# A graph network's setup in another order: sorting test first, zeros of the sent tables after its row numbers

**Profiler page.** How to read it: one execution, slowest core, us unless ns; L and a number is a source line. 1 busy time by engine, 2 the same in 40 slices (tenths; PEclk the granted TensorE clock), 3 DMA queues, 4 the chain that set the end, 5 groups by cost and what they waited for, 6 DMA issues and landing times. The chain is left out here.

```text
span 4058.5 us, 87182 instructions
## 1 busy us (share of the span) xinstructions
PE 2616.5 (64%) x27690; PEld 2068.2 (51%) x27690; DVE 2774.1 (68%) x6543; ACT 1309.7 (32%) x2946; POOL 2813.3 (69%) x2423
## 2 busy tenths in 40 slices
PE   0677676777777775888856777775767777233332
PEld 0455555555555554666645555554555555233332
DVE  2455555455555555556648888886999998688887
ACT  0233333332333332454434444442333333111111
POOL 0577777777777774776767777664777775777775
PEclk9777777777777776999987888777888899555555
DMA  6566666666666665677743444444777775233222
GB/s 274 137 135 130 132 134 136 132 133 130 138 126 134 136 132 95 145 161 162 158 106 99 111 106 110 102 102 126 191 193 190 190 194 164 64 72 72 67 71 58
DMA packets 1022870, 532.46 MB, mean 131 GB/s; under 512 B 720786, under 2 KB 947549, under 8 KB 1021174
## 3 DMA queue, kind: packets, MB, share of 16 engines
q1 hardware_dynamic: 909622, 422.02, 40.8%
q0 software_dynamic: 111456, 83.89, 14.2%
q10 hardware_dynamic: 1728, 25.76, 1.5%
HBM read 318.17 MB, written 213.26 MB: 131 GB/s over the span
## 5 line engine op out<-in xcount | busy, mean ns | idle before, releaser
L2481 POOL DMA_INDIRECT sent_sum<-x_all,m_scat_idx x392 | 644.1, 1643 | 271.2 <-DMA sent_sum<-x_all,m_scat_idx 143.6
L3257 POOL DMA_INDIRECT f_h_rows<-h_t,f_index x441 | 497.8, 1129 | 187.9 <-issue 123.6
L2996 POOL DMA_INDIRECT f_rows<-y_t,f_index x441 | 451.5, 1024 | 179.6 <-issue 122.5
L3516 POOL DMA_INDIRECT f_rows<-z_t,f_index x441 | 440.4, 999 | 167.1 <-issue 132.0
L2469 POOL DMA_INDIRECT x_all<-in_x,m_idx x392 | 425.4, 1085 | 138.3 <-issue 118.8
L552 PE MATMUL bank<-f_rows,f_S 128*128 128x64 bf16 x1127 | 179.7, 238 | 405.1 <-DVE f_third L2245 384.6
L552 PE MATMUL bank<-f_third,f_S 128*128 128x64 bf16 x3381 | 437.6, 217 | 0.0
L552 PE MATMUL bank<-f_rest,f_S 128*128 128x64 bf16 x3381 | 437.3, 218 | 0.0
L2792 DVE TENSOR_TENSOR x_all<-bank,m_r_parts 128x512 f32<-128x512 f32 x147 | 82.0, 558 | 476.0 <-ACT m_r_parts L2639 476.0
L552 PEld LDWEIGHTS bank<-f_third,f_S 128*128 128x128 bf16 x3381 | 374.6, 114 | 0.0
L552 PEld LDWEIGHTS bank<-f_rest,f_S 128*128 128x128 bf16 x3381 | 373.3, 114 | 0.5
(11 more groups left out here) (293 smaller groups left out, 7808.4 us busy)
## 6 DMA issues: line engine op xcount, KB each, us to landing
f_w_rows<-w_t SPq DMA_DIRECT2D x49, 576.0 KB
sent_sum<-x_all ACTq DMA_DIRECT2D x12, 2096.0 KB, 29.8
m_src_row<-in_src_lin SPq DMA_DIRECT2D x49, 512.0 KB
w_t<-x_all SPq DMA_DIRECT2D x49, 512.0 KB
f_own<-own_t SPq DMA_DIRECT2D x98, 256.0 KB, 2.7
h_t<-f_h_out SPq DMA_DIRECT2D x98, 256.0 KB
z_t<-f_z_out SPq DMA_DIRECT2D x98, 256.0 KB
m_in_parts<-parts_t SPq DMA_DIRECT2D x49, 432.0 KB, 4.3
```

The lines of the kernel that those rows point to most:

```text
L2481: pool.indirect_dma_start(sent_sum[k], bass.IndirectOffsetOnAxis(ap=scat_idx[e.h][:, t:t + 1], axis=0), rows_b[e.h][:, t, :], None, comput ...
L2996: pool.indirect_dma_start(in_rows[b.h][:, k, :], None, y1_t, bass.IndirectOffsetOnAxis(ap=sums.index[b.h][:, k:k + 1], axis=0)).then_inc(r ...
L3257: pool.indirect_dma_start(h24_rows[b.h][:, k, :], None, h24_t, bass.IndirectOffsetOnAxis(ap=sums.index[b.h][:, k:k + 1], axis=0)).then_inc ...
L3516: pool.indirect_dma_start(in_rows[b.h][:, k, :], None, z3_halves, bass.IndirectOffsetOnAxis(ap=sums.index[b.h][:, k:k + 1], axis=0)).then_ ...
```

**Old kernel.**

- time, median of 3 runs: 4056.0 us (4048.13 to 4064.06)
- the profiled execution: 4062.11 us, span 4058.5 us
- mean granted TensorE clock: 0.789 of full speed
- busy share of the span: PE, VectorE, ScalarE, GpSimd: 64%, 68%, 32%, 69%
- DMA over the span: 532.46 MB, mean 131 GB/s
- queue of the zeros (q10): 25.76 MB, 1728 packets

**Reference program.**

```python
src = src[_o]
dst = dst[_o]                      # _o = argsort(dst)
...
def _L0_gnn_ref(nodes, edges, senders, receivers, We1, be1, We2, be2, Wn1, bn1, Wn2, bn2):
    edge_in = jnp.concatenate([edges, nodes[senders], nodes[receivers]], axis=-1)
    e = jax.nn.relu(edge_in @ We1 + be1) @ We2 + be2
    sent_agg = jax.ops.segment_sum(e, senders, num_segments=N_NODES)
    recv_agg = jax.ops.segment_sum(e, receivers, num_segments=N_NODES)
    node_in = jnp.concatenate([nodes, sent_agg, recv_agg], axis=-1)
    n = jax.nn.relu(node_in @ Wn1 + bn1) @ Wn2 + bn2
    return nodes + n
...
x = _layernorm(x + _L0_gnn_ref(x, edge_attr_64, src, dst, ...), axis=-1)
x = _layernorm(x + _L1_gnn_ref(x, edge_index, edge_weight, L1_gnn_W, L1_gnn_b), axis=-1)
x = _layernorm(x + _L2_gnn_ref(x, edge_attr_16, ..., node_type_2, src, dst, edge_type_3), axis=-1)
x = _layernorm(x + _L3_gnn_ref(x, edge_weight, L3_gnn_W, L3_gnn_b, src, dst), axis=-1)
```

**Patch.** The two blocks become one. SyncE issues the loads of the sorting test at once. ScalarE issues the weight loads, waits until the row numbers are back, and then issues the zeros. GpSimd and VectorE do the small preparations (identity, the three memsets) ahead of the test's work; the scaling of `Wconv` and the transposes of `Wsign` move to the test's end on VectorE, with a bank of their own. One meeting of all engines falls away.

```diff
-            @block.sync
-            def _(sp):
-                for dst, src in loads:
-                    sp.dma_start(dst[:] if not isinstance(dst, bass.AP) else dst, src).then_inc(setup_load, 16)
-
-                sp.wait_ge(zeroed, 3)
-                for dst, src in late:
-                    sp.dma_start(dst, src).then_inc(late_load, 16)
-                sp.wait_ge(setup_load, 16 * len(loads))
-                sp.wait_ge(late_load, 16 * len(late))
...
-            @block.scalar
-            def _(act):
-                act.wait_ge(zeroed, 3)
-                for tab in sent_sum:
-                    clear(act, tab, cleared)
...
                 sp.wait_ge(s["back"], 48)
                 sp.wait_ge(s["flag"], 1)
                 sp.wait_ge(s["rel_stored"], 32)
+                sp.wait_ge(setup_load, 16 * len(loads))
+                sp.wait_ge(late_load, 16 * len(late))
+
+            @block.scalar
+            def _(act):
+                for dst, src in loads:
+                    act.dma_start(dst[:] if not isinstance(dst, bass.AP) else dst, src).then_inc(setup_load, 16)
+
+                act.wait_ge(s["zeroed"], 3)
+                for dst, src in late:
+                    act.dma_start(dst, src).then_inc(late_load, 16)
+                act.wait_ge(s["back"], 48)
+                for tab in sent_sum:
+                    clear(act, tab, cleared)
...
             @block.vector
             def _(dve):
+                dve.memset(W5[:], 0.0).then_inc(s["zeroed"], 1)
+                dve.memset(Wsign[:], 0.0).then_inc(s["zeroed"], 1)
+                dve.memset(zeros, 0.0).then_inc(s["zeroed"], 1)
                 links = Links(dve, s["link"], 0)
...
                 dve.tensor_copy(sorted_flag[:], flag[:, 0:1]).then_inc(s["flag"], 1)
+                dve.wait_ge(setup_load, 16 * len(loads))
+                dve.tensor_scalar(Wconv[:], Wconv[:], 1.0 - ALPHA, None, ALU.mult).then_inc(s["wsign_ready"], 1)
+                dve.wait_ge(s["zeroed"], 3)
+                dve.wait_ge(s["wsign_t"], 3)
+                dve.tensor_copy(Wsign[0:D, 0, :], bank[2][0:D, 0:3 * D]).then_inc(s["wsign_ready"], 1)
+                dve.tensor_copy(Wsign[D:2 * D, 1, :], bank[2][D:2 * D, 0:3 * D]).then_inc(s["wsign_ready"], 1)
```

More of the change, by code:

```diff
@@ L410, in build @@
             s = c.enter_context(phase_semaphores(nc, "fi_", (
-                "loaded", "iota", "tile", "gathered", "start", "stored", "back", "link", "bad", "total", "flag", "edges_loaded", "edges_rel", "rel_stored")))
+                "loaded", "iota", "tile", "gathered", "start", "stored", "back", "link", "bad", "total", "flag", "edges_loaded", "edges_rel", "rel_stored",
+                "zeroed", "wsign_ready", "wsign_t")))
             COLS = 4
@@ L434, in build @@
             flag = buf("flag", [1, 2])
+            Wsign_rows = buf("Wsign_rows", [D, 3, 2, D])
+            loads = [
+                (ew_all, io["ew_cols"]),
+                (We1a, io["We1"][0:P]), (We1b, io["We1"][P:P + D]), (We2, io["We2"]),
+                (Wn1a, io["Wn1"][0:P]), (Wn1b[0:D, :], io["Wn1"][D:2 * D]), (Wn1b[D:2 * D, :], io["Wn1"][P:P + D]), (Wn2, io["Wn2"]),
+                (be1, io["be1"].unsqueeze(1)), (bn1, io["bn1"].unsqueeze(1)),
+                (be2, io["be2"].unsqueeze(0).to_broadcast([P, D])),
+                (bn2, io["bn2"].unsqueeze(0).to_broadcast([P, D])),
+                (Wconv[0:D, :], io["W_conv"]), (Wconv[D:D + 1, :], io["b_conv"].unsqueeze(0)),
+                *[(Wsign_rows[:, :, copy, :], io["W_sign"].rearrange("o (m f) -> o m f", m=3)) for copy in range(2)],
+                (b_sign, io["b_sign"].unsqueeze(0).to_broadcast([P, D])),
+            ]
+            late = []
+            for m, k in enumerate((2, 4, 3, 1)):
+                cols = slice(m * D, (m + 1) * D)
+                late.append((W1234[:, cols], io[f"W{k}"].rearrange("a f h -> (a f) h")))
+            for m in range(2):
+                late.append((W5[0:EDGE_TYPES * F_EDGE, m, :], io["W5"].rearrange("a f h -> (a f) h")))
+                late.append((W5[EDGE_TYPES * F_EDGE:EDGE_TYPES * (F_EDGE + 1), m, :], io["b5"]))
             band_i = buf("band_i", [P, 3 * P], i32)
@@ L463, in _ @@
                 pool.iota(group_i[:], [[0, 1]], base=0, channel_multiplier=WIDE * P).then_inc(s["iota"], 1)
+                pool.memset(ident[:], 0.0).then_inc(ready, 1)
+                pool.memset(earlier[:], 1.0).then_inc(ready, 1)
+                pool.iota(dump_row_i[:], [[0, 1]], base=DUMP, channel_multiplier=1).then_inc(ready, 1)
+                pool.wait_ge(ready, 3)
+                pool.affine_select(out=ident[:], in_=ident[:], compare_op=ALU.not_equal, fill=1.0,
+                                   base=0, pattern=[[-1, P]], channel_multiplier=1).then_inc(ready, 1)
+                pool.affine_select(out=earlier[:], in_=earlier[:], compare_op=ALU.is_gt, fill=0.0,
+                                   base=0, pattern=[[-1, P]], channel_multiplier=1).then_inc(ready, 1)
+                pool.tensor_copy(dump_row[:], dump_row_i[:]).then_inc(ready, 1)
                 pool.wait_ge(s["tile"], 1)
@@ L522, in _ @@
                 dve.tensor_copy(sorted_flag[:], flag[:, 0:1]).then_inc(s["flag"], 1)
+                dve.wait_ge(setup_load, 16 * len(loads))
[4 more added lines that the diff above has]
+                dve.tensor_copy(Wsign[D:2 * D, 1, :], bank[2][D:2 * D, 0:3 * D]).then_inc(s["wsign_ready"], 1)
             @block.tensor
             def _(pe):
+                pe.wait_ge(ready, 6)
+                pe.wait_ge(setup_load, 16 * len(loads))
+                for m in range(3):
+                    pe.transpose(bank[2][:, m * D:(m + 1) * D], Wsign_rows[:, m, :, :].rearrange("o c f -> o (c f)"),
+                                 ident[0:D, 0:D]).then_inc(s["wsign_t"], 1)
                 pe.wait_ge(s["bad"], 1)
```

**After the run.** The edit hardly moved the run time (-0.45%).

| | before | after |
|---|---|---|
| median of 6 runs | 4061.0 us (4048.13 to 4065.93) | 4041.03 us (4033.83 to 4045.29) |
| ratio, 95% interval | | 0.9955 (0.9933 to 0.9977) |
| profiled execution, span | 4058.5 us | 4034.3 us |

The kernel is 20.0 us faster, and the interval allows 9 to 27 us (0.0023 and 0.0067 of 4061).

The account below looks back on a forecast made before the run. Before 70 us the bound was transfer, 25.76 MB of zeros in about 61 us. Zeros ending at 28 + 61 + 8 = 97 us, with the stage where it stood at about 125 us, gain 28 us: 4028 us, range 4006 to 4045.

Parts of the forecast that it names:

- the earlier start of the stage: Setup before the message stage: test, Wconv tail and one barrier pair end near 35 us; stage starts 67 us earlier, not the gain.
- the zeros would run beside the stage until about 97 us: Zeros, issued at about 28 us after the small weight loads, run beside the stage's first loads to about 97 us.
- added 8 us to the 61 us: End of the zeros: about 28 + 61 + 8 = 97 us, the 61 us being 25.76 MB on one queue.
- the packets of the two queues pass about one for one: DMA engines beside the zeros: another queue's small packets seem to pass about one for one; zeros' packets take 0.56 us each.
- where it had stood at 125 us before: Message stage at the zeros' end: at 97 us it stands where it stood at about 125 us, 28 us gained.
- the first edge load with its 1024 rows, 36 to 45 us: Stage's first loads beside the zeros: the edge load alone has 64 packets per engine, some 36 to 45 us.
- the stage start near 35 us: End of the setup: test, starting near 2 us, Wconv tail and one barrier pair end near 35 us, then the stage starts.
- the shift last to the end: GpSimd from the first scatter on: busy nearly without gaps, so the scatter's shift from 155.2 to near 127 us should last.

**Why the prediction was right, and where its size was off.**

The prediction said 28 us faster, 4028 us in a range of 4006 to 4045; measured are 4041.0 us, 20.0 us faster, with an interval of 9 to 27 us. That is in the slower part of the range. By the ratio the gain is 0.45% of the time: of its chances, the prediction had given 0.31 to a change within 0.5% and 0.63 to a larger gain, and the interval reaches into both.

**The main cause.** The gain is 17.8 us at the point where GpSimd begins its row of gathers and scatters (first scatter at 155.2 us before, 137.4 us after). It has two parts of about equal size. 8.7 us come from the setup's new order alone: with the message stage held back until the zeros had landed, the first scatter still came at 146.5 us. Before, the stage started 33.0 us after the end of the zeros, since the whole test stood between; in that run it started 2.6 us after it, and the zeros were issued 20.8 us later in exchange. The other 9.1 us is all that 45 us of message stage beside the zeros are worth, because the stage's first loads share the DMA engines with 25.76 MB of zeros: the first group's edge types were used 37.7 us after their issue, after a wait for them, against 9.3 us (issue at 94.0, use at 103.3 us) in the run where the zeros were through.

**What held.** That the earlier start of the stage would not be the gain held: the stage starts 55.3 us earlier, and 17.8 us are left. That the zeros would run beside the stage until about 97 us held: they land at 98.2 us. The prediction had added 8 us to the 61 us that they take, from no row that it names; measured is 71.3 us beside the stage against 62.3 us with the stage held back, 9.0 us. That the packets of the two queues pass about one for one held: from 55 to 84 us, while both queues had work waiting, SyncE's queue moved 714 packets and the zeros' queue 714, and so did the late weight loads beside the zeros in the trace before (784 and 784 from 14 to 42 us). (Over 26 to 100 us the counts are 1994 and 1728, but these depend on how much there was to move: with 1,792 of the edge rows not loaded they are 1340 and 1725.) The Trainium skill (DMA: Bandwidth & Descriptors, Queues, rings and completion order) states that a DMA engine takes turns between its queues packet by packet; the equal counts agree with it.

**The term that was mis-sized.** The prediction put the stage, when the zeros end, where it had stood at 125 us before, 23 us into the stage. Counted back from the first scatter it stood where it had been at 155.2 - (137.4 - 98.2) = 116.0 us, 14 us into it, so the progress beside the zeros was overrated by 9 us, and nearly all of the difference between 28 and 17.8 us lies there. What the prediction held against that progress was the first edge load with its 1024 rows, 36 to 45 us. This was the wrong load. With only 128 of these rows loaded in the first two groups, the last window load was issued 28 us earlier, but the windows were still used only at 98.5 us instead of 100.3 us, and the first scatter came at 139.3 us. With the two loads of 51 rows (edge features and edge types) split into 48 and 3 rows as well, the bytes unchanged, the types were ready at 70.9 us, the windows at 80.3 us, and the first scatter came at 130.3 us. So in these kernels it is the shape of the two 51-row loads, and not their bytes, that holds the first group. The types are issued ahead of the edge load, and their 37.7 us from issue to use were the same with and without its rows. That a load waits for the packets before it on the few engines that it runs on fits this, but no row shows single engines; and since the split was run only with the shorter edge load, what the edge load would cost the windows once the 51-row loads are spread stays open.

**What was missed.** The prediction had the stage start near 35 us; it starts at 46.7 us, because ScalarE needs 16.7 us to issue the twelve transfers of zeros and the other engines meet it only then. Before, the same issue was hidden. These 11.7 us look like the missing 9 us, but they are not: with four of the transfers issued before the meeting and eight after it, the stage started at 35.0 us, as predicted, and the first scatter came at 137.5 us, as with the change.

**The part of the change that works against it.** Judged by the first scatter, holding the zeros back until the row numbers are there costs more than it saves. With the zeros issued right behind the weight loads, the test got slower and the stage began at 61.5 us, but the first scatter came at 127.7 us, 9.7 us earlier. In the time this run was at 0.9943 (0.9917 to 0.9969) of the kernel before, which does not separate it from the change at 0.9955 (0.9933 to 0.9977). The kernel with the issue in two parts, whose first scatter is that of the change (137.5 us), was run beside it on the same chip, twelve times each: the medians are 4027.7 and 4038.2 us, 10.5 us apart, about as far as the first scatters; no interval on record compares these two directly.

**What stays open.** The prediction let the shift last to the end, because GpSimd is busy nearly without gaps from there on; in the trace before, GpSimd was busy for 1043 of the 1438 us from 102 to 1540 us, most of the message stage, and the shift does not stay exact. The message stage's last scatter was at 1580.3 us before and 1569.2 us after, 11.1 us apart instead of 17.8, and the two spans are 24.2 us apart, although the code behind the setup is the same. In the other traces the last scatter follows the first just as roughly: with the stage held back it was at 1574.1 us, with the 51-row loads split at 1553.6 us, with the zeros right behind the weights at 1553.9 us. So an earlier first scatter is not lost on the way, but its size is not kept to the microsecond. Six runs of one kernel lie 11 to 18 us apart, so these differences are within that spread; no run here divides them further.

**What to carry to other kernels.**

A large transfer that nobody waits for yet still sets when everything behind it starts, if its packets share the engines with the first small loads of the next stage: price the overlap by what stands before each of those loads in the queues, not by the time in which the stage is running, and look at the shape of the loads, not only at their bytes. Try such a transfer as early as its source is ready: here its end moved with its start (12.7 us earlier at the start, 17.3 us at the end), and the first scatter came 9.7 us earlier although the test beside it got slower. An earlier start of a stage is worth only what its first wait lets through; look for the load on which its first consumer waits before counting the gain.

**What the runs showed of the hardware that was not expected.**

Two loads of 51 rows of 4 KB, split into 48 and 3 rows each, were ready 18.9 us earlier beside the zeros (use at 89.7 and 70.9 us). While two queues both had work waiting, they moved the same number of packets, 714 each in 29 us, although these carried 10.68 MB in one queue and 0.82 MB in the other. The issue of a transfer can stand long in its engine: one load of 9 rows took SyncE 28.9 us to issue, while 1024 rows of 256 bytes stood before it; with 128 rows before it the issue took 0.34 us.
